# Norms by logarithm, exponential and a Newton step, and two operations of VectorE moved to GpSimd

**Profiler page.** The page is one execution under the profiler, slowest core; times in us unless marked ns, Lnnn a source line. Parts: engine busy times, 40 slices in busy tenths (PEclk is TensorE's granted clock), DMA queues, the critical chain, the costliest instruction groups (busy, mean ns, idle before and its releaser), DMA issues.

```text
span 2028.3 us, 47737 instructions
## 1 busy us (share of the span) xinstructions
PE 1647.5 (81%) x13589; PEld 1258.1 (62%) x13590; DVE 1557.1 (77%) x4805; ACT 1237.8 (61%) x4663; POOL 1197.8 (59%) x1953
## 2 busy tenths in 40 slices
PE   3899999999983868888888888888888888589980
PEld 2677777777772735666666666566666666456660
DVE  1488888888886258898988998888899888556667
ACT  2566776666761347777877777777777786322220
POOL 2356666666664165676676776767667654246661
PEclk9999999999996878999999998998998998689995
DMA  3500000000001140000000000000000000011114
GB/s 120 135 8 15 15 15 15 14 13 12 15 12 42 35 138 7 13 10 15 14 10 14 10 14 14 9 14 13 11 14 9 14 9 4 21 45 49 50 44 124
DMA packets 76615, 58.56 MB, mean 29 GB/s; under 512 B 20928, under 2 KB 68192, under 8 KB 76256
## 3 DMA queue, kind: packets, MB, share of 16 engines
q1 hardware_dynamic: 55280, 33.11, 6.0%
q0 software_dynamic: 8448, 17.35, 3.7%
q10 hardware_dynamic: 12784, 6.94, 1.2%
HBM read 35.83 MB, written 19.44 MB: 27 GB/s over the span
## 4 chain that ended last, share of the span: by engine, by line
DVE 31%; PE 20%; issue 20%; POOL 15%; ACT 9%; SPq 1%; ACTq 1%; DMA 1%; POOLq 0%; DVEq 0%
PE bank L1822 5%; ACT probs L976 5%; POOL r_norm L719 5%; PE bank L2231 3%; PE bank L2243 3%; DVE neg_top L1120 3%; POOL picked L711 2%; ACT o L1028 2%; DVE pT L1103 2%; PE bank L1883 2%; POOL lists L759 2%; DVE x L1389 2%; DVE neg_top L1493 1%; DVE cosine L1173 1%; DVE probs L1486 1%
## 5 line engine op out<-in xcount | busy, mean ns | idle before, releaser
L976 ACT ACTIVATE probs<-probs,neg_top 128x130 f32<-128x130 f32 (+1 forms) x1024 | 397.5, 393 | 33.4 <-DVE neg_top L1480 20.7
L1822 PE MATMUL bank<-ident,probs 128*128 128x128 f32 x1624 | 276.4, 303 | 132.9 <-POOL probs L733 38.8
L1822 PEld LDWEIGHTS bank<-ident,probs 128*128 128x128 f32 x1624 | 202.6, 155 | 203.5 <-issue 65.2
L719 POOL TENSOR_TENSOR r_norm<-norm,minus_half 128x16 f32<-128x16 f32 x64 | 187.2, 2925 | 134.6 <-DVE norm L1426 131.5
L976 ACT ACTIVATION_READ_ACCUMULATOR probs<-probs,neg_top 128x1 f32 x1024 | 195.6, 191 | 0.0
L1103 DVE COPY pT<-bank 128x512 f32<-128x512 f32 (+2 forms) x272 | 154.7, 569 | 41.9 <-PE bank L1822 41.8
L649 POOL TENSOR_TENSOR probs<-probs,inv_sum 128x512 f32<-128x512 f32 x128 | 132.8, 1038 | 82.7 <-DVE inv_sum L1129 82.7
L871 ACT ACTIVATE probs<-bank,neg_top 128x128 f32<-128x128 f32 x512 | 178.4, 367 | 0.4 <-DVE neg_top L1120 0.4
L859 ACT ACTIVATE pT<-bank 128x512 f32<-128x512 f32 x192 | 114.5, 597 | 86.1 <-PE bank L1822 86.1
L733 POOL TENSOR_TENSOR probs<-probs,inv_sum 128x512 f32<-128x512 f32 x128 | 131.7, 1049 | 59.5 <-DVE inv_sum L1505 59.5
L2043 PE MATMUL bank<-d_wkv,xT 128*128 128x512 f32 x256 | 163.1, 726 | 0.7 <-ACT xT L859 0.7
(11 more groups left out here) (344 smaller groups left out, 4991.9 us busy)
## 6 DMA issues: line engine op xcount, KB each, us to landing
f_w<-in_L_ffn_W SPq DMA_DIRECT2D x32, 256.0 KB, 5.9
probs<-lists SPq DMA_DIRECT2D x72, 64.5 KB, 1.8
f_w<-results_of ACTq DMA_DIRECT2D x16, 256.0 KB, 3.8
ctx_in<-in_ctx SPq DMA_DIRECT2D x64, 48.0 KB, 1.8
xin<-in_x SPq DMA_DIRECT2D x32, 64.0 KB
rows_in<-t_b SPq DMA_DIRECT2D x1, 2048.0 KB, 12.8
xin<-X SPq DMA_DIRECT2D x32, 64.0 KB
t_b<-in_L_ffn_b SPq DMA_DIRECT2D x1, 2048.0 KB, 11.4
```

The source lines that it names most:

```text
L719: nc.gpsimd.tensor_tensor(r_norm[:, at], norm2[:, at], minus_half[:, at], ALU.pow).then_inc(r_norm_ready[w], 1)
L976: done = nc.scalar.activation(probs[:, unit % 2, k, first:], sims[:, unit % 2, k, first:], ACT.Exp, bias=neg_top[:, unit, k:k + 1], accum_ ...
L1822: return nc.tensor.transpose(out, src, ident[0:k, 0:k])
```

**Timings so far.**

| what | value |
|---|---|
| time, median of 3 runs | 2033.36 us (2031.88 to 2033.55) |
| the profiled execution: its own time, its span | 2030.1 us, 2028.3 us |
| TensorE matmul, busy | 1647.5 us (81%) |
| VectorE, busy | 1557.1 us (77%) |
| ScalarE, busy | 1237.8 us (61%) |
| GpSimd, busy | 1197.8 us (59%) |
| r_norm on GpSimd (L719), first and last start | 715.5 us, 1685.4 us |

**Computes.**

```python
def _l2norm(t):
    n = jnp.sqrt(jnp.sum(t * t, axis=-1, keepdims=True))
    return t / jnp.maximum(n, 1e-12)
...
q = _l2norm(q) * q_scale
k = _l2norm(k) * k_scale
sim = jnp.einsum('bhid,bhjd->bhij', q, k) * SCALE
...
x = _layernorm(x + _L1_attn_ref(x, ...), axis=-1)
x = _layernorm(x + _L1_xattn_ref(x, ctx_768, ...), axis=-1)   # ends in ... @ Wo + bo
```

**Patch.** The power on GpSimd is replaced by three parts: a logarithm and an exponential on ScalarE (`guessed_norms`), which give a first value of the inverse norm, and a Newton step of four operations on GpSimd (`inverse_norms`), each of which waits for the one before it by a semaphore. The first value is taken deliberately scaled by GUESS, which the constant of the Newton step makes up for. On ScalarE the guess for k stands between the first four and the last four exponentials of unit 0, the guess for q ahead of unit 1. q's scaling to unit length (`unit_length` 2 and 3) and the addition of bo (`x_offset`) go from VectorE to GpSimd. Three calls name the table set of ScalarE for the stages.

```diff
+        GUESS = 0.5 ** (1 / 3)
...
             def inverse_norms(s, w):
 
-                pool.wait_ge(norm2_ready[w], s.times(1, 1))
                 at = NORMS[w]
-                nc.gpsimd.tensor_tensor(r_norm[:, at], norm2[:, at], minus_half[:, at], ALU.pow).then_inc(r_norm_ready[w], 1)
+                n = "kq".index(w)
+                pool.wait_ge(r_guess_ready, s.times(2, n + 1))
+                nc.gpsimd.tensor_tensor(r_error[:], norm2[:, at], r_norm[:, at], ALU.mult).then_inc(r_error_ready, 1)
+                pool.wait_ge(r_error_ready, s.times(6, 3 * n + 1))
+                nc.gpsimd.tensor_tensor(r_error[:], r_error[:], r_norm[:, at], ALU.mult).then_inc(r_error_ready, 1)
+                pool.wait_ge(r_error_ready, s.times(6, 3 * n + 2))
+                nc.gpsimd.tensor_tensor(r_error[:], newton_top[:].broadcast_to([128, HEADS]), r_error[:], ALU.subtract)\
+                    .then_inc(r_error_ready, 1)
+                pool.wait_ge(r_error_ready, s.times(6, 3 * n + 3))
+                nc.gpsimd.tensor_tensor(r_norm[:, at], r_norm[:, at], r_error[:], ALU.mult).then_inc(r_norm_ready[w], 1)
 
             def unit_length(s, n):
 
-                pool.wait_ge(r_norm_ready["k"], s.times(1, 1))
+                pool.wait_ge(r_norm_ready["kkqq"[n]], s.times(1, 1))
...
+            def x_offset(s):
+                pool.wait_ge(x4_ready, s.times(1, 1))
+                nc.gpsimd.tensor_tensor(x_bias[:, s.parity, :], x1[:, 0, :], x_bo[:], ALU.add).then_inc(x_bias_ready, 1)
...
                 d_rsqrt(h(2), FRONT)
+                x_offset(h(-1))
                 unit_length(h(1), 1)
                 d_rsqrt(h(-2), BACK)
                 unit_length(h(1), 0)
                 inverse_norms(h(1), "q")
+                unit_length(h(1), 2)
                 normalise_probs(h(0), 1)
                 keep(h(-2))
+                unit_length(h(1), 3)
...
+            def guessed_norms(s, w):
+                at = NORMS[w]
+                n = "kq".index(w)
+                act.wait_ge(norm2_ready[w], s.times(1, 1))
+                if s.start > 0:
+                    for half in range(2):
+                        act.wait_ge(unit_ready[2 * n + half], s.times(1))
+                nc.scalar.activation(r_norm[:, at], norm2[:, at], ACT.Ln, scale=GUESS ** -2).then_inc(log_ready, 1)
+                act.wait_ge(log_ready, s.times(2, n + 1))
+                nc.scalar.activation(r_norm[:, at], r_norm[:, at], ACT.Exp, scale=-0.5).then_inc(r_guess_ready, 1)
...
                 d_exps(h(0), 0, first_four)
+                guessed_norms(h(1), "k")
                 d_exps(h(0), 0, last_four)
...
                 x_queries(h(-1))
+                guessed_norms(h(1), "q")
                 d_exps(h(0), 1, first_four)
...
-            def unit_length(s, n):
-
-                dve.wait_ge(r_norm_ready["q"], s.times(1, 1))
-                halves = raw_qk(s, n).rearrange("p (h d) -> p h d", d=HD)
-                nc.vector.tensor_tensor(halves, halves, r_norm[:, n * UNIT:(n + 1) * UNIT].unsqueeze(2)
-                                        .broadcast_to([128, UNIT, HD]), ALU.mult).then_inc(unit_ready[n], 1)
...
             def x4_norm(s):
+                if s.start > 0:
+                    dve.wait_ge(x_bias_ready, s.times(1))
                 d_normalise(s, MIDDLE, x1[:, 0, :], y[:, 0, :]).then_inc(x4_ready, 1)
-                dve.wait_ge(x4_ready, s.times(1, 1))
-                nc.vector.tensor_tensor(x_bias[:, s.parity, :], x1[:, 0, :], x_bo[:], ALU.add).then_inc(x_bias_ready, 1)
...
-                unit_length(h(0), 3)
...
-                unit_length(h(1), 2)
```

More of the change, by code:

```diff
@@ L294, in build @@
         norm2, r_norm = sb("norm2", 128, 2 * HEADS), sb("r_norm", 128, 2 * HEADS)
+        r_error, newton_top = sb("r_error", 128, HEADS), sb("newton_top", 128, 1)
         d_stats, d_mean_var = sb("d_stats", 128, 4, 6), sb("d_mean_var", 128, 4, 2)
@@ L402, in build @@
         norm2_ready, r_norm_ready = ({w: sem(f"{name}_{w}") for w in "kq"} for name in ("norm2_ready", "r_norm_ready"))
+        log_ready, r_guess_ready, r_error_ready = sem("log_ready"), sem("r_guess_ready"), sem("r_error_ready")
         d_neg_top_ready = [sem(f"d_neg_top_ready{n}") for n in range(4)]
@@ L582, in _ @@
             nc.gpsimd.memset(half[:], 0.5)
+            nc.gpsimd.memset(newton_top[:], 1.5 / GUESS)
             nc.gpsimd.memset(eps5[:], 1e-5)
@@ L762, in _ @@
             unit_length, pick, spread_rows, normalise_probs = map(staged, (unit_length, pick, spread_rows, normalise_probs))
-            d_rsqrt, inverse_norms, null_probs, keep = staged(d_rsqrt), staged(inverse_norms), staged(null_probs), staged(keep)
+            d_rsqrt, x_offset, inverse_norms, null_probs, keep = staged(d_rsqrt), staged(x_offset), staged(inverse_norms), staged(null_probs), staged(keep)
             def d_half(h):
@@ L859, in copy @@
                 drained(use, name, nc.scalar.activation(out, src(b), func, **kw))
+            nc.scalar.preload_act_table_set("natural_log_exp_and_others")
             copy(SETUP, "wvT", 0, c_wvT[:], lambda b: b[:, 0:XH])
@@ L950, in _ @@
             AQ.run(act, a_half)
+            nc.scalar.preload_act_table_set("gelu_and_others")
             for e in range(E):
@@ L1036, in x5_turned @@
                 copy(DQ, "x5T", s, x2T[:, 0, :], lambda b: b[:, 0:T])
+            guessed_norms = staged(guessed_norms)
             d_exps, x_turned, normed_turned, raw, q_turned = map(staged, (d_exps, x_turned, normed_turned, raw, q_turned))
@@ L1588, in _ @@
             front_variance, front_norm, summed, squared_norms = map(staged, (front_variance, front_norm, summed, squared_norms))
-            unit_length, k_turned, v_copy, x_values, nulls = map(staged, (unit_length, k_turned, v_copy, x_values, nulls))
+            k_turned, v_copy, x_values, nulls = map(staged, (k_turned, v_copy, x_values, nulls))
             biased, maxima, clipped, x_maxima = map(staged, (biased, maxima, clipped, x_maxima))
```

**After the run.** New time over old: 0.9906, so faster.

| kernel | median | lowest to highest |
|---|---|---|
| before | 2032.62 us (4 runs) | 2030.36 to 2033.55 us |
| changed | 2013.06 us (4 runs) | 2012.22 to 2014.48 us |

The ratio is 0.9906, with a 95% interval of 0.9889 to 0.9923: the change gains 0.9%, some 19 us, where 54 us were forecast.

The account below looks back on a forecast made before the run. VectorE was taken to set the pace. Per half step, 3.3 - 1.3 - 0.4 + 0.8 = 2.4 us, less about 0.7, left 1.7; over 32 half steps 54 us, so 1979 us, between 1940 and 2014.

Parts of the forecast that it names:

- VectorE paces the stage: Second layer's half steps: VectorE, busy 624.44 of 700 us, sets the pace of about 31.5 us, idling about 3.4.
- two scalings of 1142 ns and one addition of 1029 ns off VectorE, 3.3 us per half step: Moving two scalings of q and one bias addition to GpSimd was to take 3.3 us per half step off VectorE.
- The allowance of 0.7 us: Per half step, about 0.7 us of the 2.4 lost to TensorE and to VectorE's stalls beside GpSimd's added operations.
- What the guesses give back: ScalarE's logarithm and exponential amid the exponentials delay VectorE's reciprocal about 1.3 us for k, perhaps 0.4 for q, per half step.
- The wait for d_rstd: VectorE's 0.77 us wait before x was to go, GpSimd finishing its norms sooner: a gain of 0.8 us per half step.
- the forecast's 1.7 us: Net gain forecast per half step of the second layer, after all terms; over 32 half steps, 54 us.

**Why the prediction was wrong.**

The change made the kernel 0.9% faster, 2032.62 to 2013.06 us, where 1979 us had been forecast. The main cause of so small a gain is that the operations taken off VectorE held only 1.7 us of work per half step, not 3.3 us, and that the guesses on ScalarE gave nearly all of that back in waits. Of the names below, x is the layer norm's output, summed and place belong to the second layer's experts and their lists, hot marks the chosen expert, and null_sims reads a result of TensorE.

- **That VectorE paces the stage** held. With the norms alone changed, GpSimd was busy 382 us of 700 instead of 486, and the kernel was slower, 2053.15 us, as VectorE's work stayed and its waits grew by 0.95 us per half step. TensorE was busy 606 us of 700 in the changed kernel and 626 with the guesses left out, so it was not the limit.
- **The step that failed: two scalings of 1142 ns and one addition of 1029 ns off VectorE, 3.3 us per half step.** VectorE's work fell by 1.73 us, from 27.76 to 26.03 us. The mean durations held stalls beside GpSimd's scaling of the probabilities (1.04 us each, in pairs). One of the two scalings of q in a half step took 0.68 us and the other, beside such a pair, 1.57 us. Without stalls the two would take 1.36 us and the addition an estimated 0.28 us (a 128x128 addition with one operand in PSUM, y, took 278 ns), 1.65 us in all, so about 1.7 us of the 3.3 were stall. Most of it, 1.2 us, did not leave with the operations. It passed to other operations of VectorE that such a neighbour can hold up: the first summed grew from 339 to 882 ns, place from 622 to 852 ns, hot from 219 to 366 ns and the second summed from 426 to 575 ns.

  Another 0.35 us of the 3.3 were never busy time of their own, since the records of successive VectorE instructions overlap, mostly by some 0.08 us each, 4.89 us per half step before and 4.54 us after. So 3.3 - 1.2 - 0.35 gives about the 1.73 us measured; that the undisturbed 1.65 us comes as near is in part luck.

  That GpSimd's scaling of the probabilities makes the stalls of x, hot and place was shown by cutting it to 4 columns per head: x fell from 643 to 340 ns, hot to 222 ns and place to 454 ns. The two summed stand beside GpSimd's copies in the changed kernel, the first beside that into staged_x in every half step; that these copies hold them up was read from the timeline and not tested. Cutting the scaling of q on GpSimd, which the change had brought there, moved neither these durations nor the time (2013.09 us).
- **The allowance of 0.7 us** for stalls of VectorE and for TensorE together took the stalls for something that GpSimd's added operations would bring. They were already in the durations that it subtracted. Growing waits alone came to 0.59 us (0.47 and 0.12 us, below), so the whole allowance was used up without any stall.
- **What the guesses give back** was sized well: 1.3 and 0.4 us forecast, 1.44 us more wait for the exponentials measured. With the guesses left out and the Newton step started from a constant, the kernel took 1960.10 us, 53 us less, with VectorE's work unchanged at 26.0 us. That is 1.7 us per half step, and the wait for the exponentials fell by 1.46 us.
- **The wait for d_rstd** (GpSimd's inverse deviation, ahead of the x that is normalised) went as forecast, 0.76 to 0.04 us per half step against a term of 0.8. Moving k's guess behind the exponentials took 1.03 us off the wait for them, gave back 0.36 us there and 0.59 us ahead of null_sims, and ran in 2002.26 us.
- **A wait that the sum had only in its allowance:** VectorE's wait for TensorE's transposes (qkT) rose by 0.47 us. It fell to 0.99 us without the guesses and to 0.53 us with the short scaling of the probabilities, so it seems to follow the time at which TensorE gets its operands; this was not tested by itself.

The sum by what was measured: 1.73 - 1.44 + 0.72 - 0.47, and 0.12 us of smaller waits off that, makes 0.42 us per half step, or 13 us of the 18 by which the profiled spans differ. Against the forecast's 1.7 us the work is 1.6 us short, and the other terms together are 0.3 us better than forecast. Of the other 5 us, 2.7 stand already at the first choice of an expert in the first layer, at 120 us, which the change does not touch; the cause of the rest stays open.

The Trainium skill, page "SBUF — State Buffer", section "Who interferes with whom", says that a VectorE instruction with two SBUF inputs, or one in a 2-port mode such as tensor_scalar can enter, contends with a GpSimd instruction that reads SBUF, and that the one that comes second blocks until the first is through. The trace agrees: in the changed kernel place ends at 1209.96 us behind GpSimd's scaling of the probabilities (1209.93), and summed at 1210.76 behind the copy into staged_x (1210.62), while the reduce neg_top takes 1.18 us beside that scaling and 1.22 us away from it, as the page says that reduces do not contend.

The moves alone, with the power on GpSimd as before, took 2007.42 us, a ratio of 0.9894 (0.9876 to 0.9913) against 0.9906 (0.9889 to 0.9923) for the whole change. What the new norms add on top of the moves is not told apart from nothing by these intervals, and if anything they cost. Without the moves they cost 1.1%. That hides two large terms: with the moves and a Newton step from a constant the kernel took 1960.10 us, 47 us less than with the moves and the powers, and the two guesses took 53 us back.

**What to carry to other kernels.**

Before a mean duration is subtracted from an engine's work, look at its minimum and median, and at what the other engine did in the long ones. Here most of the stall stayed when the stalled operations left, 1.2 us of about 1.7, and the next ones that could be stalled took it. Count as sure only the undisturbed duration. And short operations put into a queue in which another engine awaits the end can cost more than their own length: here four operations of 217 ns cost 1.7 us per half step, about twice their length.

**What the runs showed of the hardware that was not expected.**

An operation of 16 columns on VectorE (place) took 264 ns in the mean where it fell across the border between two multiplications of GpSimd (the moves alone), and 852 ns where it fell inside one (the changed kernel). A 128x8 tensor_scalar (hot) took 222 ns with the short scaling of the probabilities and 366 ns in the mean with the full one. The changed kernel's timeline has one of 500 ns, and GpSimd's pair beside it ends at 1200.02 us:

```profile
1197.99 2.03 POOL L749 TENSOR_TENSOR probs<-probs,inv_sum 128x512 f32<-128x512 f32 x2
1198.14 0.97 DVE L1426 TENSOR_SCALAR x<-y,d_mean_var,d_rstd 128x128 f32<-128x128 f32 x1
...
1199.55 0.50 DVE L1246 TENSOR_SCALAR hot<-expert,first_of 128x8 f32<-128x8 f32 x1
```

x starts 0.15 us into the pair and ends at 1199.11, about when the first of its two operations must end; hot ends at 1200.05, when the second has. The stall seems to go the other way as well: GpSimd's copy into staged_x took 1175 ns in the mean before, and 735 ns after. Before, q's scaling on VectorE ran beside it, in the timeline from 1220.81 to 1221.40 us. With the norms alone changed and that scaling on VectorE, the copy took 1180 ns; with the moves alone it took 779 ns.
